# A four-layer transformer on one core: expert results scattered home inside the block turns and loaded plainly, where they were stored in sorted order and gathered at the end

## The chip, the core and the metric

The kernel runs on one core of a Trainium2 chip. The metric is device microseconds of one execution, of the slowest (here the only) core. The engines are TensorE (PE in the rows; its weight loads are PEld), VectorE (DVE), ScalarE (ACT), GpSimd (POOL) and SyncE (SP), which here issues DMAs only. A difference under about 0.3% can't be told from no change on this kernel.

## What is computed

Input x is 16 rows of 256 tokens with 128 channels (4096 tokens). Four layers follow each other; each adds an attention-like part and a feed-forward part to x, both of the same normalised x:

```python
x = L0_attn_x
xn = _layernorm(x, axis=-1)
x = x + _L0_attn_ref(xn, ...) + _L0_ffn_ref(xn, L0_ffn_Wr, L0_ffn_W1, L0_ffn_W2)
...
# _L0_ffn_ref: 8 experts, the best 2 per token, at most cap = 1280 tokens per expert
probs = jax.nn.softmax(xf.astype(jnp.float32) @ Wr, axis=-1)
topk_probs, topk_experts = jax.lax.top_k(probs, TOP_K)
for e in range(N_EXPERTS):
    ...
    h = jax.nn.relu(xe @ W1[e]) @ W2[e]
    y = y.at[idx].add(g[:, None] * h)
# _L2_ffn_ref: 8 experts, the best one per token, with biases
h1 = jnp.maximum(jnp.einsum('th,ehf->etf', xt, W1) + b1[:, None, :], 0.0)
ye = jnp.einsum('etf,efh->eth', h1, W2) + b2[:, None, :]
onehot = jax.nn.one_hot(idx, n_exp, dtype=xt.dtype)
y = jnp.einsum('te,eth->th', onehot, ye) * gate[:, None]
```

The attention of layers 0, 2 and 3 is softmax attention with 16 heads of 8 channels. Layer 1 is a linear recurrence and a mixture of 15 small experts, layer 3 has a dense gated feed-forward part. Layers 0 and 2 alone are touched by the change.

## The kernel before

**Turns.** Each layer runs first a phase A (normalise, transpose, router logits), then turns -2 to 16 (`run_turns`, L212). Turn n computes the scores and exponents of row n's 16 heads, the row maxima of row n+1 and the projections of row n+2. `turn_steps` (L119) writes the order of a turn's steps, and every engine walks that same list and does its own part of each step; nobody reorders. A step is a letter and a number: T*h* are the key scores of head *h* on PE and their exponents on ACT, S*h* the row scores for the next row and their maximum on DVE, P0 and P1 (after heads 6 and 7) the projections of the row after next, D*h* a marker after each head. Behind P1, POOL makes float16 pairs of the projections (L902, L910, L912), SP stores them packed (step K0 after head 9, `pack`, L1426), and ACT reads them back spread over the partitions into `stk` (K1 after head 12, K2 after head 15). The next turn's first scores need the first of these reads.

**Blocks.** In layers 0 and 2 each token goes to its experts only. POOL scatters the normalised token rows (tile `XN`, 32 tiles of 128 tokens) to DRAM in expert order (`sorted_x`, L942): 64 indirect DMAs in layer 0 (two choices per token), 32 in layer 2. Their spread over the turns is the table `SCATTERS`. The sorted rows make blocks of 128 tokens of one expert: 72 in layer 0, 39 in layer 2. A block is three steps of a turn: X*i* (PE transposes the block's tokens `xsb`, L636), H*i* (first matrix, L603) and Y*i* (second matrix, L611, in layer 2 also the bias, L615). Layer 0 has nine blocks in each of turns 3 to 10, layer 2 three in each of turns 1 to 13.

**Loads of blocks.** `xsb`, the weights `wb` and the result `ysb` have a ring of places: six in layer 0, three in layer 2. `load` (L1413) on SP reads the expert's number, issues the 514 KB of weights, in layer 2 a bias row, and then the 64 KB of tokens. At step Y*i* SP waits until PE has finished Y*i* (`Y_full`), loads the block that takes the same place next (i+6 or i+3), and then stores the result with a plain DMA to `sorted_y` (L1424), after DVE has copied it out of PSUM (L1309).

So in a turn of layer 2, with its steps
```
T0 S1 X0 D0 T1 S0 X1 D1 T2 S3 D2 O3 M1 T3 S2 H0 ... T8 S9 Y0 D8 V0 T9 S8 D9 V1 K0 ... T12 S13 Y1 D12 K1 ... T14 S15 Y2 D14 ...
```
the tokens of the next turn's X1 are loaded after this turn's Y1.

**Getting the results home.** From turn 11 (layer 0) or 14 (layer 2) on POOL gathers the results back in token order with indirect DMAs (L960), one per tile and choice (64 and 32), into `XN` and `XT`. DVE multiplies them by the gate and adds them to X (`combine`, L1165, with L1177, L1182 and L1185 for each tile), from turn 12 in layer 0 and turn 15 in layer 2, spread over the heads by `combined_at`. Six tiles' worth of work and the last attention output follow behind the last turn; POOL then computes 1/sqrt (L863, L864) for the next layer's phase A.

**Start.** DVE clears `wb` (L973), SP writes these zeros over all of `sorted_x` with three DMAs (L1482). Layer 0 also searches each expert's capacity threshold bit by bit, three bits a turn in turns 1 to 10 (steps C and c), and applies it in turn 11 (steps u, U).

## Time and profile before

| what | value |
|---|---|
| three timed runs | 1870.58, 1874.2, 1876.49 us; median 1874.2 us |
| the profiled execution | 1884.4 us, its span 1882.6 us |
| busy share of the span | PE 84%, PEld 54%, DVE 64%, ACT 41%, POOL 22% |
| chain that ended last, by engine | PE 58%, DVE 20%, issue 10%, POOL 6%, DMA 3% |
| mean granted TensorE clock | 0.92 of full speed |
| DMA | 145.10 MB, mean 77 GB/s |

The span is from the first instruction to the last. "Chain that ended last" follows each instruction back to what released it. In windows of the trace, a turn is counted here from the first exponent of one turn (ACT L823) to the first of the next. By that, turn 0 of layer 0 begins at 99.8 us, layer 1 at 632.0 us, layer 2 at 980.5 us (its turn 0 at 1058.3, its turn 14 at 1414.8), layer 3 at 1461.9 us.

### The profile page before, as it was taken

The page shows a single profiled execution, that of the slowest core. Times are in us where ns is not written, and L with a number is a line of the kernel's source. Part 1 is how long each engine was busy: PE and PEld are TensorE (multiplying, and loading weights), DVE is VectorE, ACT ScalarE, POOL GpSimd, SP SyncE. Part 2 cuts the span into 40 slices and gives each one's busy share as a digit, 9 for nine tenths or more (in the row PEclk, how much of TensorE's full clock was granted, in tenths as well). Part 3 has the DMA queues.
Part 4 walks back from the last instruction along what each step waited for, and adds up shares of the span by engine and source line. Part 5 has one row for each costly group of instructions (what it writes and reads, how often), then busy time and mean ns, then how long its engine had stood idle before and what let it go on. Part 6 is the DMA issues. An engine that isn't in the chain of part 4 may idle for free.

```text
span 1882.6 us, 43262 instructions
## 1 busy us (share of the span) xinstructions
PE 1580.3 (84%) x12679; PEld 1008.1 (54%) x12679; DVE 1199.1 (64%) x3418; ACT 766.5 (41%) x1715; POOL 405.3 (22%) x520
## 2 busy tenths in 40 slices
PE   5378799999878669999984698888987699999998
PEld 4123566666533558878873255555553355555554
DVE  6746455655678576676775456556567577777774
ACT  1033344454344323333330255555565144444444
POOL 2465000100367111112133400000007300000000
PEclk9997899999989679999985689999999599999999
DMA  8121666666222000000001323343332111111110
GB/s 256 41 78 61 184 197 181 180 206 180 69 71 59 1 1 1 0 0 0 0 1 36 100 77 116 123 123 117 99 107 57 39 44 46 45 45 45 45 45 10
DMA packets 136539, 145.10 MB, mean 77 GB/s; under 512 B 15176, under 2 KB 118400, under 8 KB 136192
## 3 DMA queue, kind: packets, MB, share of 16 engines
q1 hardware_dynamic: 104192, 106.20, 18.8%
q10 hardware_dynamic: 26112, 25.17, 4.5%
q0 software_dynamic: 6144, 12.60, 2.3%
q8 instruction: 48, 0.79, 0.2%
q14 instruction: 43, 0.35, 0.1%
HBM read 104.65 MB, written 39.52 MB: 77 GB/s over the span
## 4 chain that ended last, share of the span: by engine, by line
PE 58%; DVE 20%; issue 10%; POOL 6%; DMA 3%; DVEq 1%; SPq 1%; ACT 1%; ACTq 0%; POOLq 0%
PE pO L709 8%; PE pH L603 6%; PE pY L611 6%; PE pT_ L577 5%; PE pH L509 5%; DVE X L1322 4%; PE pS L656 3%; PE pT_ L575 3%; DVE mx L1288 3%; PE pS L678 3%; PE pS L542 2%; POOL sorted_x L942 2%; PE pT_ L493 2%; DVE stk L1295 2%; POOL XN L960 2%
## 5 line engine op out<-in xcount | busy, mean ns | idle before, releaser
L823 ACT ACTIVATE pex<-pT_ 128x512 f32<-128x512 f32 (+1 forms) x768 | 428.5, 562 | 565.4 <-PE pT_ L577 319.1
L1288 DVE TENSOR_REDUCE mx<-pS 128x2 f32<-128x512 f32 x512 | 346.5, 689 | 119.7 <-PE pS L554 106.8
L577 PE MATMUL pT_<-stk 32*128 32x256 f16 x1024 | 199.2, 284 | 73.3 <-DVE mx L1288 31.1
L554 PE MATMUL pS<-stk 32*128 32x256 f16 x1024 | 209.3, 292 | 22.5 <-DVEq L1032 17.5
L709 PE MATMUL pO<-pex,va 128*9 128x256 f32 (+1 forms) x3072 | 198.8, 378 | 2.0 <-ACT pex L823 2.0
L816 ACT ACTIVATE wb<-pH,b 128x256 f32<-128x256 f32 x256 | 107.5, 471 | 189.7 <-PE pH L509 189.7
L910 POOL CAST qk<-qkf 128x512 f16<-128x512 f32 x48 | 29.6, 618 | 648.7 <-DVE qkf L1261 327.7
L577 PEld LDWEIGHTS pT_<-stk 32*128 32x128 f16 x1024 | 55.1, 93 | 195.2 <-issue 80.2
L509 PE MATMUL pH<-XT,w 128*128 (+1 forms) x512 | 134.8, 386 | 0.0
L603 PE MATMUL pH<-xsT,wb 128*128 128x128 f32 x888 | 132.0, 294 | 1.8 <-ACT hbs L794 1.8
L611 PE MATMUL pY<-wb,hbs 128*128 128x128 f32 x888 | 125.3, 284 | 2.2 <-DVE ysb L1309 2.2
L603 PEld LDWEIGHTS pH<-xsT,wb 128*128 128x128 f32 x888 | 113.3, 200 | 23.7 <-issue 16.4
L828 ACT ACTIVATE xts<-pO 128x256 f32<-128x256 f32 x192 | 74.0, 385 | 123.0 <-PE pO L709 123.0
L1295 DVE SCALAR_TENSOR_TENSOR stk<-pS,stk 128x512 f16<-128x512 f32 x96 | 66.3, 691 | 85.0 <-PE pS L678 85.0
L611 PEld LDWEIGHTS pY<-wb,hbs 128*128 128x128 f32 x888 | 108.4, 192 | 18.1 <-issue 12.8
L1285 DVE TENSOR_REDUCE mx<-pS 128x1 f32<-128x128 f32 x256 | 74.1, 290 | 63.4 <-PE pS L551 47.1
L709 PEld LDWEIGHTS pO<-pex,va 128*9 128x9 f32 x3072 | 66.3, 91 | 81.2 <-issue 30.7
L942 POOL DMA_INDIRECT sorted_x<-XN,slot x96 | 93.2, 971 | 59.3 <-DVEq L1073 32.2
L1286 DVE TENSOR_REDUCE mx<-pS 128x1 f32<-128x256 f32 x256 | 105.8, 413 | 0.0
L551 PE MATMUL pS<-stk 32*128 32x256 f16 (+1 forms) x512 | 88.3, 253 | 8.2 <-DMA stk<-packed_qk 8.2
L509 PEld LDWEIGHTS pH<-XT,w 128*128 128x128 f32 x512 | 89.6, 193 | 9.9
L656 PE MATMUL pS<-XT,wq 128*128 (+1 forms) x256 | 89.1, 458 | 3.9 <-DVE qkf L1254 1.6
(191 smaller groups left out, 2791.3 us busy)
## 6 DMA issues: line engine op xcount, KB each, us to landing
wb<-in_w SPq DMA_DIRECT2D x111, 514.0 KB, 3.8
stk<-packed_qk ACTq DMA_DIRECT2D x96, 256.0 KB, 2.8
packed_qk<-qk SPq DMA_DIRECT2D x144, 128.0 KB, 2.1
xsb<-sorted_x SPq DMA_DIRECT2D x111, 64.0 KB, 3.3
sorted_y<-ysb SPq DMA_DIRECT2D x111, 64.0 KB, 3.0
sorted_x<-wb SPq DMA_DIRECT2D x3, 1536.0 KB, 12.3
X<-in_x SPq DMA_DIRECT2D x4, 512.0 KB, 6.3
w<-in_w SPq DMA_DIRECT2D x2, 1024.0 KB, 6.7
```

The costliest lines, as they stand in the source:

```text
L509: ins = pe.matmul(bank[:, half * T:(half + 1) * T], w, XT[:, bass.ts(turn.row(), T)], start=True, stop=True)
L554: return pe.matmul(bank[:, part * T:(part + 1) * T], stk[rows, side, j, part * P:(part + 1) * P], stk[rows, side, j, T:2 * T], start=True, ...
L577: return pe.matmul(bank[:, part * T:(part + 1) * T], key, stk[rows, side, j, 0:T], start=True, stop=True)
L603: ins = pe.matmul(pH[:, local % 2, f * P:(f + 1) * P], wb[:, place_, f * P:(f + 1) * P], xsT[:, ring, :], start=True, stop=True)
L611: ins = pe.matmul(pY[:, 0:P], hbs[:, ring, f * P:(f + 1) * P], wb[:, place_, FF + f * P:FF + (f + 1) * P], start=(f == 0), stop=(f == NF - ...
L656: ins = pe.matmul(bank[:, n * T:(n + 1) * T], w[:, which, :], XT[:, bass.ts(turn.row(2), T)], start=True, stop=True)
L709: ins = pe.matmul(pO[32 * g:32 * g + DH + 1, q0:T], va[:, par ^ back, kc, h, :], pex[:, h % 8, kc * T:kc * T + T - q0], start=(kc == 0), s ...
L816: ins = act.activation(hb[:, k % 4, half * T:(half + 1) * T], bank[:, half * T:(half + 1) * T], ACT.Relu, bias=b1[1][:, 2 * k + half:2 * k ...
L823: act.activation(pex[:, k % 8, 0:n], bank[:, 0:n], ACT.Exp).then_inc(s("T_free"), 1)
L942: pool.indirect_dma_start(XS, bass.IndirectOffsetOnAxis(ap=slot[:, choice, t:t + 1], axis=0), XN[:, t, :], None).then_inc(sem("sorted_out" ...
L1286: ins = dve.tensor_reduce(mx[:, 1, j, col:col + 1], bank[:, P:P + T], AX.X, ALU.max)
L1288: ins = dve.tensor_reduce(mx[:, :, j, col], bank.rearrange("p (c n) -> p c n", c=2), AX.X, ALU.max)
```

## The change

**Results.** Each sorted token row gets one element more, the row of the result buffer to which its result belongs (`XN` and `xsb` are 129 wide; rows that no token takes get a spare place of their own from a new constant). At step Y*i* DVE copies that element to `home` as an integer and the result to `ysb`; then POOL scatters `ysb` with one indirect DMA to `home_y` in token order, inside the block turns: 72 in layer 0, 39 in layer 2. The plain stores and the 96 gathers at the ends of the two layers are gone. In turn 14 SP waits for all scatters and loads the results with plain DMAs, eight groups of four tiles, 16 DMAs in layer 0 and 8 in layer 2. DVE combines from turn 14, head 6, on.

**Reloads.** A place is reloaded only after its result's scatter has landed (`homed`), and two Y steps later in SP's list: Y2 reloads Y0's place, and the last two of a turn's blocks are reloaded at the end of SP's turn.

**Places in the turns.** Layer 0 has six blocks a turn in turns 2 to 13. Its capacity search moves one turn later (turns 2 to 11), the cut to turn 12. The scatters of tokens are spread anew, and choice 0 of all tiles goes before choice 1, with a wait for all 32 to land and a copy between.

**Start.** The clearing of `wb` is gone. The sorted buffers are one per layer and filled from a constant in DRAM by five DMAs, for both layers together 111 blocks of 129 x 128 elements.

```diff
-BLOCKS_A_TURN = {0: 9, 2: 3}
-BLOCK_TURNS = {0: range(3, 11), 2: range(1, 14)}
-SCATTERS = {0: {-2: 6, -1: 13, 0: 15, 1: 15, 2: 15}, 2: {-2: 16, -1: 16}}
+BLOCKS_A_TURN = {0: 6, 2: 3}
+BLOCK_TURNS = {0: range(2, 14), 2: range(1, 14)}
+SCATTERS = {0: {-2: 8, -1: 18, 0: 19, 1: 19}, 2: {-2: 6, -1: 13, 0: 13}}
...
-SEARCH_TURNS = range(1, 11)
-CAPACITY_TURN = 11
+SEARCH_TURNS = range(2, 12)
+CAPACITY_TURN = 12
+COMBINE_FROM = {0: (14, 6), 2: (14, 6)}
+HOME_LOADS = {0: {14: range(0, 8)}, 2: {14: range(0, 8)}}
+HOMES_A_LOAD = 4
+HOME_LAG = 2
...
-        XN = sb("XN", [P, NT, P])
+        XN = sb("XN", [P, NT, P + 1])
...
+                        if kind == "Y" and l in SORTED:
+                            place_ = place_in(turn, k)[0]
+                            pool.wait_ge(s("Y_free"), PRIMED + turn.use("Y") + local + 1)
+                            settle(pool, sem("pool_settled"))
+                            pool.indirect_dma_start(
+                                YH, bass.IndirectOffsetOnAxis(ap=home[:, place_:place_ + 1], axis=0),
+                                ysb[:, place_, :], None).then_inc(sem(f"homed{place_}"), 16)
...
+                        if choice == 1 and t == 0:
+                            pool.wait_ge(sem("sorted_out"), 16 * NT)
+                            chain.link(pool.tensor_copy(XN[:, :, P], homef[:, 1, :]))
...
-            dve.memset(wb[:, :, :], 0.0).then_inc(sem("zeroed"), 1)
...
-                        dve.wait_ge(sem(f"ys_out{place_}"), PRIMED - 16 + tokens_in(turn, nth))
+                        dve.tensor_copy(home[:, place_:place_ + 1], xsb[:, place_, P:P + 1])
                         dve.tensor_copy(ysb[:, place_, :], yb[:, 0:P]).then_inc(s("Y_free"), 1)
...
+            def load_homes(l, chunks):
+                for ring in range(RING_IN):
...
+                    sp.wait_ge(sem(f"homed{ring}"), 16 * n_out)
...
+                for c in chunks:
+                    tiles = slice(HOMES_A_LOAD * c, HOMES_A_LOAD * (c + 1))
+                    for choice in range(TOPK[l]):
+                        to = XN[:, tiles, 0:P] if choice == 0 else XT_tiles[:, tiles, :]
+                        first = 1 + (choice * NT + tiles.start) * P
+                        sp.dma_start(to, YH[first:first + HOMES_A_LOAD * P, :].rearrange("(t p) e -> p t e", p=P))\
+                          .then_inc(sem(f"fetched{c}"), 16)
...
+            def refill(turn, k):
...
+                place_, nth = place_in(turn, k)
+                sp.wait_ge(sem(f"homed{place_}"), tokens_in(turn, nth))
+                load(l, place_, turn.count(per, k + ring - first))
...
-                        sp.wait_ge(s("Y_full"), PRIMED + done)
-                        if turn.loop is not None or per * turn.n - first + k + ring < BLOCKS[l]:
-                            load(l, place_, next_)
-                        store(l, place_, this)
+                    elif kind == "Y" and l in SORTED and k >= HOME_LAG:
+                        refill(turn, k - HOME_LAG)
...
+                nb = blocks_of(l, turn.n)[1]
+                for k in range(max(0, nb - HOME_LAG), nb):
+                    refill(turn, k)
```

**SP in the loop of layer 2**, from the packed stores of a turn to its reload of the second place. Names are tensors (out<-in), `[waits ...]` names the semaphores. First the kernel before, where this is the reload at Y1, then the changed kernel, where the reload of place 0 (at Y2) and that of place 1 (at the turn's end) follow each other:

```order
L1436 DMA packed_qk<-qk16 128x512 [waits L2_spread0,L2_spread1]
L1436 DMA packed_qk<-qk16 128x2x256 x2
L1451 REGISTER_ALU
L1415 ISA [waits L2_Y_full]
...
L1416 DMA wb<-in_w_2 128x1028
...
L1420 DMA xsb<-sorted_x 128x128
L1424 ISA [waits L2_Y_free]
L1424 DMA sorted_y<-ysb 128x128
```

```order
L1445 DMA packed_qk<-qk16 128x512 [waits L2_spread0,L2_spread1]
L1445 DMA packed_qk<-qk16 128x2x256 x2
L1456 ISA
L1412 ISA [waits homed0]
...
L1413 DMA wb<-in_w_2 128x1028
...
L1417 DMA xsb<-sorted_x2 128x129
L1412 ISA [waits homed1]
```

The load of tokens stood behind a wait for PE's end of Y1; it now stands behind the landing of the scatter that POOL issues after Y1.

**POOL at the start of layer 2**, turns -2, -1 and 0, before and changed:

```order
L942 DMA sorted_x<-XN,slot 9216x128 [waits places_ready]
L942 DMA sorted_x<-XN,slot 9216x128 x15
L882 COPY xtb<-XT 128x256
L942 DMA sorted_x<-XN,slot 9216x128 x8
L910 CAST qk16<-qkf 128x512 [waits L2_S_free]
L912 TENSOR_TENSOR qk16<-qkf,qk16 128x2x256 [waits L2_pool_chain]
L942 DMA sorted_x<-XN,slot 9216x128 x8
L882 COPY xtb<-XT 128x256
L910 CAST qk16<-qkf 128x512 [waits L2_S_free]
L912 TENSOR_TENSOR qk16<-qkf,qk16 128x2x256 [waits L2_pool_chain]
```

```order
L955 DMA sorted_x2<-XN,slot 4992x129 [waits places_ready]
L955 DMA sorted_x2<-XN,slot 4992x129 x5
L891 COPY xtb<-XT 128x256
L955 DMA sorted_x2<-XN,slot 4992x129 x6
L915 CAST qk16<-qkf 128x512 [waits L2_S_free]
L917 TENSOR_TENSOR qk16<-qkf,qk16 128x2x256 [waits L2_pool_chain]
L955 DMA sorted_x2<-XN,slot 4992x129 x7
L891 COPY xtb<-XT 128x256
L955 DMA sorted_x2<-XN,slot 4992x129 x6
L955 DMA sorted_x2<-XN,slot 4992x129 [waits L2_S_free]
L915 CAST qk16<-qkf 128x512
L955 DMA sorted_x2<-XN,slot 4992x129 [waits L2_pool_chain]
```

Ahead of turn -1's float16 pairs stand 12 scatters instead of 24; turn 0 has 13 that it did not have, two of them between and ahead of its pairs, five behind them.

**POOL in a block turn of layer 0** (the loop bodies), from the addition behind P1 on, before and changed:

```order
L902 TENSOR_TENSOR qkf<-qkf 128x512 [waits L0_S_free]
L244 ISA
L910 CAST qk16<-qkf 128x512 [waits L0_pool_chain]
L244 REGISTER_ALU
L912 TENSOR_TENSOR qk16<-qkf,qk16 128x2x256 [waits L0_pool_chain]
```

```order
L907 TENSOR_TENSOR qkf<-qkf 128x512 [waits L0_S_free]
L245 ISA
L915 CAST qk16<-qkf 128x512 [waits L0_pool_chain]
L245 REGISTER_ALU
L923 REGISTER_ALU [waits L0_pool_chain]
L925 DMA home_y<-ysb,home 17409x128 [waits L0_Y_free]
L917 TENSOR_TENSOR qk16<-qkf,qk16 128x2x256
```

The scatter of Y2 now stands, with its wait for DVE's copy, between the two float16 instructions; five more scatters stand elsewhere in the turn.

## Rows read from the trace of the kernel before

**Rows 1.** Windows of layer 0's turns: stretch, its length, busy (instructions) of each engine, clock, DMA share, GB/s
```profile
core 0: us, PE busy (x) PEld busy (x) DVE busy (x) ACT busy (x) POOL busy (x), PEclk, DMA share, GB/s
...
99.80:127.30 27.50, 23.03 (x151) 8.46 (x149) 14.37 (x24) 10.52 (x20) 18.16 (x20) 0.98 0.21 65
...
189.70:237.90 48.20, 37.15 (x316) 27.21 (x317) 21.62 (x59) 18.21 (x38) 3.57 (x4) 0.86 0.62 191
237.90:274.60 36.70, 34.51 (x317) 25.31 (x318) 21.68 (x59) 17.95 (x38) 3.57 (x4) 1.00 0.62 188
...
494.40:530.00 35.60, 26.39 (x179) 10.75 (x178) 25.05 (x54) 11.09 (x21) 19.25 (x20) 0.76 0.21 56
530.00:582.00 52.00, 40.79 (x345) 16.68 (x345) 44.34 (x119) 21.74 (x40) 35.87 (x38) 0.97 0.27 74
582.00:605.80 23.80, 20.30 (x162) 7.35 (x162) 19.83 (x56) 11.09 (x20) 17.22 (x19) 0.86 0.22 59
```

**Rows 2.** Timeline of PE in turn 6: start us, us, engine, line, operation, tiles
```profile
337.78 1.16 PE L603 MATMUL pH<-xsT,wb 128*128 128x128 f32 x8
338.77 1.06 PE L611 MATMUL pY<-wb,hbs 128*128 128x128 f32 x8
```

**Rows 3.** Timeline at the start: DVE's clearing and its first statistics
```profile
2.07 5.20 DVE L973 MEMSET wb<- 128x6168 f32 x1 [2.07 <-issue]
...
10.17 0.49 DVE L1182 BATCH_NORM_STATS2 st<-X 128x6 f32<-128x128 f32 x2
```

**Rows 4.** DMA issues on the page: KB each, median us to landing
```profile
sorted_x<-wb SPq DMA_DIRECT2D x3, 1536.0 KB, 12.3
X<-in_x SPq DMA_DIRECT2D x4, 512.0 KB, 6.3
```

**Rows 5.** Chain of waits at the first blocks of layer 0: start us, us, what
```profile
188.01 3.61 DMA sorted_x<-XN,slot
...
194.65 4.85 DMA xsb<-sorted_x
```

**Rows 6.** Timeline of POOL in turn 0: what it waited for
```profile
114.58 1.26 POOL L902 TENSOR_TENSOR qkf<-qkf 128x512 f32<-128x512 f32 x1 [5.06 <-DVE qkf L1254]
...
119.01 1.17 POOL L912 TENSOR_TENSOR qk<-qkf,qk 128x512 f16<-128x512 f32 x1
```

**Rows 7.** Timeline of DVE in the last turn of layer 0: two combined tiles
```profile
605.82 0.34 DVE L1177 SCALAR_TENSOR_TENSOR X<-XN,gk,X 128x128 f32<-128x128 f32 x1
...
606.75 0.32 DVE L1177 SCALAR_TENSOR_TENSOR X<-XN,gk,X 128x128 f32<-128x128 f32 x1
```

**Rows 8.** Timeline of POOL at the start of layer 2, to turn -1's float16 pairs
```profile
1019.13 1.13 POOL L942 DMA_INDIRECT sorted_x<-XN,slot  x1 [13.35 <-DVEq L1073]
...
1049.60 0.63 POOL L910 CAST qk<-qkf 128x512 f16<-128x512 f32 x1
```

**Rows 9.** Chain of waits from Y1 of one turn of layer 2 to X1 of the next
```profile
1235.66 0.09 PE pY L615
...
1237.76 2.92 DMA xsb<-sorted_x
...
1240.81 0.30 PE pH L636
```

**Rows 10.** Line L636 (steps X): what its engine sat idle for, us and times
```profile
  DMA xsb<-sorted_x: 21.3, 12
```

**Rows 11.** Windows of layer 2: two turns, then turns 2 to 13 together
```profile
1188.70:1215.20 26.50, 23.59 (x211) 13.99 (x213) 15.70 (x32) 14.44 (x36) 2.10 (x3) 0.94 0.36 111
1215.20:1239.60 24.40, 21.72 (x209) 12.79 (x209) 15.05 (x30) 14.27 (x36) 2.11 (x3) 1.00 0.38 116
1111.60:1414.80 303.20, 270.66 (x2509) 159.66 (x2509) 184.44 (x361) 172.25 (x421) 25.27 (x36) 0.97 0.37 110
```

**Rows 12.** Timeline at the end of layer 2: POOL, then DVE
```profile
1455.85 3.51 POOL L857 TENSOR_SCALAR wf<-wf 128x384 f32<-128x384 int32 x3
1460.72 1.11 DVE L986 TENSOR_SCALAR XN<-X,MV,rstd 128x128 f32<-128x128 f32 x4 [2.32 <-POOL rstd L864]
```

More of the change, by code:

```diff
@@ L458, in expert_in, with homes_in @@
             return rounds * 16 if turn.layer == 0 else rounds * 32 + 16 * before_in
-        def fetched(l, t):
-            return 16 * TOPK[l] * (t // GATHERS + 1) + (0 if l == 0 else 16 * TOPK[0] * NT // GATHERS)
+        def homes_in(l):
+            return 16 * sum(TOPK[m] for m in SORTED if m <= l)
         def used_at(turn, kind, k):
@@ L889, in take_turn @@
                     sorts = SCATTERS[l].get(turn.n, 0) if l in SORTED and turn.loop is None else 0
-                    gathers_now = GATHERS_A_HEAD[l].get(turn.n, 0) if l in SORTED and turn.loop is None else 0
-                    if gathers_now:
-                        pool.wait_ge(s("S_free"), PRIMED + turn.use("S"))
-                        pool.wait_ge(s("row_staged"), PRIMED + min(B, turn.n + 2))
                     for kind, k, local in turn.steps:
-                        if kind == ("S" if turn.n < 0 else "D") and k < sorts and turn.n > -2:
-                            scatter(1)
+                        if kind == ("S" if turn.n < 0 else "D") and sorts and turn.n > -2:
+                            scatter(sorts * (k + 1) // H - sorts * k // H)
                         if kind == "P" and k == 1:
@@ L982, in phase_a @@
                     combine(l, {}, {}, range(NT + 2), gathered=False)
+                if l in SORTED:
+                    dve.wait_ge(sem("ld_home"), full["ld_home"])
+                    chain.link(dve.tensor_copy(XN[:, :, P], homef[:, 0, :]))
                 for g in range(NT // 4):
@@ L1190, in combined_at @@
             def combined_at(l, n, h):
-                turns = B - COMBINE_FROM[l]
-                first, last = ((NT * (H * (n - COMBINE_FROM[l]) + hh)) // (H * turns) for hh in (h, h + 1))
-                return [t for t in range(first, last) if t < 2 * (B - 2)]
+                in_turns = 2 * (B - 2)
+                first_n, first_h = COMBINE_FROM[l]
+                steps, at = H * (B - first_n) - first_h, H * (n - first_n) + h - first_h
+                return range(in_turns * at // steps, in_turns * (at + 1) // steps) if at >= 0 else ()
             def row_stats(c_, tile):
@@ L1279, in take_turn @@
                     elif kind == "D":
-                        if l in SORTED and turn.n >= COMBINE_FROM[l]:
+                        if l in SORTED and turn.loop is None:
                             combine(l, final, stats, combined_at(l, turn.n, k))
@@ L1379, in take_turn @@
                             settle(dve, sem("dve_settled"))
+                if l == 0 and turn.n == LOOPS[0][0] - 1:
+                    tc.pad(SEARCHES_A_TURN * MARKS_A_SEARCH)
                 tc.leave()
@@ L1419, in load @@
                     sp.dma_start(wb2[:, ring, :], d["b2_2"][bass.ds(e, 1), :]).then_inc(sem(f"w_in{ring}"), 16)
-                sp.dma_start(xsb[:, ring, :], XS[bass.ts(k, P), :]).then_inc(sem(f"xs_in{ring}"), 16)
-            def store(l, ring, k):
-                sp.wait_ge(sem(f"L{l}_Y_free"), PRIMED + k + 1)
-                sp.dma_start(YS[bass.ts(k, P), :], ysb[:, ring, :]).then_inc(sem(f"ys_out{ring}"), 16)
+                sp.dma_start(xsb[:, ring, :], XS[l][bass.ts(k, P), :]).then_inc(sem(f"xs_in{ring}"), 16)
+            def load_homes(l, chunks):
+                for ring in range(RING_IN):
+                    n_out = sum(len(range(ring, BLOCKS[m], IN_FLIGHT[m])) for m in SORTED
+                                if m <= l and ring < IN_FLIGHT[m])
+                    sp.wait_ge(sem(f"homed{ring}"), 16 * n_out)
+                rows = HOMES_A_LOAD * (chunks[-1] + 1) // 2
+                sp.wait_ge(sem(f"L{l}_row_staged"), PRIMED + rows)
+                for c in chunks:
[5 more added lines that the diff above has]
+                          .then_inc(sem(f"fetched{c}"), 16)
             def pack(turn, s):
@@ L1437, in pack @@
                       .then_inc(s("packed"), 16)
+            def refill(turn, k):
+                l = turn.layer
+                ring, per = IN_FLIGHT[l], BLOCKS_A_TURN[l]
+                first = per * BLOCK_TURNS[l][0]
+                if turn.loop is None and per * turn.n - first + k + ring >= BLOCKS[l]:
+                    return
+                place_, nth = place_in(turn, k)
+                sp.wait_ge(sem(f"homed{place_}"), tokens_in(turn, nth))
+                load(l, place_, turn.count(per, k + ring - first))
             def sp_turn(turn):
@@ L1443, in sp_turn @@
                 ring, per = IN_FLIGHT.get(l, 0), BLOCKS_A_TURN.get(l, 0)
+                if l in SORTED and turn.loop is None and turn.n in HOME_LOADS[l]:
+                    load_homes(l, HOME_LOADS[l][turn.n])
                 for kind, k, local in turn.steps:
@@ L1446, in sp_turn @@
                         pack(turn, s)
-                    elif kind == "Y" and l in SORTED:
-                        first = per * BLOCK_TURNS[l][0]
-                        place_ = place_in(turn, k)[0]
-                        done, next_, this = (turn.count(per, k + i - first) for i in (1, ring, 0))
-                        sp.wait_ge(s("Y_full"), PRIMED + done)
-                        if turn.loop is not None or per * turn.n - first + k + ring < BLOCKS[l]:
-                            load(l, place_, next_)
-                        store(l, place_, this)
+                    elif kind == "Y" and l in SORTED and k >= HOME_LAG:
+                        refill(turn, k - HOME_LAG)
                     elif kind == "w":
```

76 lines of the change are left out of this document (32 added, 44 removed).

## The prediction, made before the changed kernel was run

> **What bounds the kernel now.** I read the windows of the turns first, since the layers have different limits, then the chain of waits inside one turn of each kind, then what POOL and SP stand behind. In layer 0 PE bounds the nine-block turns: 34.5 of 36.7 us busy at a clock of 1.00 [rows 1]. The turns without blocks are bound by a loop of latency instead: P1, DVE, POOL's pairs, packed store, read into `stk`, next turn. In turn 0, POOL gets P1's result at 114.58 and ends the pairs at 120.2, and the next turn begins at 127.3 [rows 1, 6]. Turn 3 is 11.5 us longer than the turns after it, since PE waits for the first blocks. In layer 2 the turns take 24.4 to 26.5 us with 21.7 to 23.6 us of PE [rows 11], and the chain of waits runs through one reload: PE ends Y1 at 1235.75, SP issues the tokens' load at 1237.76, it lands 2.92 us later, and the next turn's X1 starts at 1240.81 [rows 9]. Steps X waited for that DMA 12 times, 21.3 us in all [rows 10], the first loads of layer 0 among them. So this path has no slack, and the change lengthens it.
>
> The sum is made against the profiled execution (1884.4 us, span 1882.6); the median of the timed runs is 10.2 us lower, and I carry the difference over to it.
>
> **Start: 0.** The clearing costs 5.20 us of DVE, and the statistics start at 10.17 us, behind it [rows 3]. Without it they can start when the first quarter of x has landed, some 6 us [rows 4]: 4 us gained. Three more token scatters stand ahead of turn -1's pairs (8 + 9 instead of 6 + 8) at 1.265 us each (from 1019.13 to 1049.60 are 24 of them and a copy) [rows 8]: 3.8 us lost, as POOL is what turn 0 waits for. Filling the sorted buffers moves 7.3 MB from DRAM to DRAM, not 4.7 MB from SBUF. The three DMAs of 1.5 MB before landed 12.3 us after their issue with about two and a half in the queue [rows 4], so some 5 us each; 7.3 MB at that pace take 24 us from 29 us on, hidden up to the first scatter near 68 us. At half that pace, since it reads DRAM as well, they end near 77 and cost 9 us. I take the hidden case: the source is long rows.
>
> **Layer 0, turns 0 to 2.** In turn 0 POOL idles 5.06 us before P1's result [rows 6]. It now has 18 scatters, a copy, and a wait for all 32 rows of choice 0 between the previous pairs and this one, where 13 stood: 5 x 1.265 plus a landing of 3.61 [rows 5] less the issue's own 0.96 plus 0.4 us is 9.4, less 5.06: +4.3. Turn 1's 17 scatters just fit; I take 28.5, 1 us over turn 0's present 27.5, for its lower clock. Turn 2 has the first blocks; its last token scatter ends 3 us into the turn, where before it ended 0.7 us ahead of turn 3, so the 11.5 us wait grows by 3.8.
>
> **Six blocks a turn.** H and Y of a block take some 0.99 us each, H by its distance from Y [rows 2], X about 0.25, so three blocks fewer are 6.7 us less: 36.7 to 30.0, and with a little more waiting 30.5. The bound from the other side is the loop of latency. The scatter of Y2 between the pairs delays them by about 1.9 us, so `stk` lands 13 to 15 us after P1, where PE has some 14 us of work: up to 32.5 us a turn. I take 30.5, since the loads of weights are thinner than in rows 1's 0.62 of DMA. The cut to capacity in turn 12 stalls PE as it does in turn 11, 35.6 us against 26.0 for each of the next two, of which some 7.5 are DVE's and the rest clock [rows 1]. So turn 14 starts at 99.8 + 31.8 + 28.5 + (30.5 + 11.5 + 3.8) + 10 x 30.5 + 38 = 549, not 582.0: **-33**.
>
> **Layer 0's end: +5.5.** A combined tile costs DVE 0.93 us [rows 7]. 28 tiles were spread over four turns, seven in turn 14, and now stand in 26 steps: 10.8 in the last ten heads of turn 14, 17 in turn 15. DVE was busy 19.83 of 23.8 us [rows 1] and now bounds these heads: +3 in turn 14, +2 behind turn 15. The loads (4.2 MB) start about 4.4 us into turn 14 and bring the first group near 8.5, DVE wants it near 7 to 8: +0.5. Layer 1 is untouched but starts 27 us earlier.
>
> **Layer 2's start: -7.7.** 24 scatters stood ahead of turn -1's pairs, from 1019.13 to 1049.60 [rows 8], and PE waited for them; 12 do now: -14.7 (12 x 1.265, less what P1 itself needs). Two of the 13 scatters of turn 0 get between the pairs: +2.5. The last one lands about when turn 1 begins, then come SP's loads: +4.5.
>
> **Layer 2, turns 2 to 13: +62.** The reload of X1's place now waits for: DVE's integer copy and its result copy (0.45 us), POOL's start (0.1 to 0.2), and the scatter from issue to landing. The one scatter whose landing the chain shows took 3.61 us [rows 5]; the plain token load, 2.92 [rows 9], is the bound below. That is 3.5 to 4.2 us per turn, 4.1 taken, with nothing to hide it: X1 stands at head 1, and all 16 heads' work behind it on PE is in order. SP's part (1236 to 1237.76) remains as it is, now behind the landing. 12 reloads x 4.1 = 49. Behind such stalls the granted clock drops: the turn at 0.94 took 2.1 us longer than that at 1.00, and the stretch has 0.97 now [rows 11]. At 0.94 throughout it would be 12.6 more (I take 13), at 0.91 25, without a drop 0.
>
> As to the scatter's price, the Trainium skill, "DMA: Bandwidth & Descriptors", section "Latency and other measured facts", gives a DMA a fixed cost of about 2 us and a software-issued one about 1 us to its first byte. By that estimate a scatter lands after some 3.0 us, not 3.61, and the 49 would be 42. The trace does not show a lone scatter's landing; that of rows 5 had others ahead of it.
>
> The same page, section "How a descriptor splits into AXI transactions", says that a piece that doesn't start on 256 bytes costs extra transactions, which the new rows of 516 bytes mostly don't. No run here shows it; by it each token load moves more slowly, and the 49 would be up to 5 more.
>
> **Layer 2's end: -3.** POOL's gathers ran on to 1455.85, then came 3.51 us of weights for layer 3 and the 1/sqrt, for which DVE waited 2.32 us at 1460.72 [rows 12]. With POOL free, phase A starts some 5 us earlier; DVE's denser combining costs 2.
>
> **Sum.** 0 - 33 + 5.5 - 7.7 + 62 - 3 = +24: 1884.4 becomes 1908, the median 1898 us (+1.3%), slower.
>
> **Rivals.**
> A, faster: the reload is cheap. The scatter's landing costs 2.9, the clock stays at 0.97, and layer 0 gains its full 33 with turns of 30: 12 x 3.5 = 42, sum -38 - 5 + 42 = -1, and with half of the wait taken up in PE's present idle time (2.7 us of 24.4 [rows 11]) -17: 1857 to 1873. For it: that idle time exists. Against: most of it lies behind X1, not between Y1 and X1. It decides below 3 us per turn. If the reload were wholly hidden, 1836.
> B, slower still: the clock falls to 0.91 or the six-block turns are bound by the latency loop, not PE (32.5 x 10 = +20): 1910 to 1930. For it: Y2's scatter between the pairs; layer 0's turn 3, behind the first wait, ran at 0.86 [rows 1]. Against: the nine-block turns held 1.00.
> C: the DRAM-to-DRAM fill is slow, +9: 1907, inside the forecast's range. For it: it reads what it writes; against: nothing waits for it before 68 us.
> D: the change doesn't do what it says, since the last scatters aren't in place by turn 14 and DVE waits for the loads: +5, no more, as layer 0's and layer 2's last blocks are done in turn 13.
>
> **Chances.** Forecast with C and D (1880 to 1915) 0.56, A 0.24, B 0.20. A lies half beyond 0.3% on the fast side. 0.3% (5.6 us) is about what this kernel's measurement can tell from no change. Faster 0.14, same 0.12, slower 0.74. The range that leaves out 2 in 10 is 1864 to 1930.
>
> **What would show it.** Right: in layer 2's turns X1 idles 4 to 5 us for the token load, turns of 29 to 31 us, turns 2 to 13 at 355 to 370 instead of 303.2; layer 0's block turns near 30.5 with PE over 0.9 busy, turn 14 near 550; layer 1 starting near 605; POOL's pairs of layer 2's turn -1 some 15 us nearer its first scatter. Wrong: X1 idle under 2 us (the scatter's landing or the path misjudged), block turns of 32 us with PE idle at head 0 for `stk` (B), PE idle before the first scatter (C).

## The result, and the profile after

The changed kernel takes **1934.2 us** (median of 8 runs, 1932.1 to 1940.9) against 1873.6 for the kernel before (8 runs beside them, 1869.8 to 1884.3). The ratio is 1.032, with a 95% interval of 1.030 to 1.035. It is slower, as forecast, but by 60.6 us where 24 were forecast, and outside the range (1864 to 1930). The profiled execution took 1934.23 us, with a span of 1932.3, so 49.7 us of span were added to that of before.

These are the windows of the stretches that answer to [rows 1, 11, 12]. The columns are as in rows 1.

```profile
core 0: us, PE busy (x) PEld busy (x) DVE busy (x) ACT busy (x) POOL busy (x), PEclk, DMA share, GB/s
101.20:130.10 28.90, 22.70 (x149) 8.13 (x149) 14.29 (x24) 10.48 (x19) 22.03 (x25) 0.92 0.22 66
130.10:157.40 27.30, 21.74 (x173) 8.47 (x171) 15.74 (x30) 10.87 (x20) 21.80 (x24) 0.88 0.28 82
157.40:205.90 48.50, 34.33 (x265) 22.14 (x266) 21.64 (x62) 15.37 (x32) 10.90 (x12) 0.76 0.44 141
205.90:506.70 300.80, 270.82 (x2379) 181.65 (x2378) 195.93 (x559) 135.82 (x289) 84.13 (x90) 0.97 0.48 146
406.80:439.00 32.20, 29.06 (x266) 19.75 (x267) 21.88 (x63) 15.10 (x33) 9.36 (x10) 1.00 0.52 151
339.10:372.90 33.80, 30.66 (x266) 20.36 (x267) 21.90 (x63) 15.12 (x32) 9.36 (x10) 0.95 0.47 144
506.70:546.00 39.30, 32.88 (x265) 21.23 (x266) 25.34 (x68) 15.07 (x33) 9.30 (x10) 0.87 0.43 125
575.10:629.00 53.90, 38.82 (x307) 14.31 (x307) 47.25 (x169) 22.55 (x41) 11.37 (x18) 0.86 0.32 85
1287.50:1318.00 30.50, 23.81 (x210) 13.42 (x209) 15.56 (x33) 14.38 (x35) 4.92 (x6) 0.89 0.31 94
1098.90:1471.10 372.20, 287.52 (x2508) 162.48 (x2508) 187.21 (x397) 172.80 (x420) 61.53 (x73) 0.89 0.31 92
...
1471.10:1552.40 81.30, 61.25 (x410) 26.11 (x410) 56.26 (x205) 27.34 (x50) 18.33 (x27) 0.79 0.19 55
```

In order, these are turns 0, 1 and 2 of layer 0, its turns 3 to 11 together, two single six-block turns of them, turn 12, the end of layer 0, one turn of layer 2, turns 2 to 13 of layer 2 together, and the end of layer 2. Set against before, the 49.7 us split like this:

| stretch | before | after | difference |
|---|---|---|---|
| start to turn 14 of layer 0 | 582.0 | 575.1 | -6.9 |
| turn 14 to layer 1 | 50.0 | 53.9 | +3.9 |
| layer 1 and the start of layer 2, to its turn 2 | 479.6 | 469.9 | -9.7 |
| layer 2, turns 2 to 13 | 303.2 | 372.2 | +69.0 |
| layer 2, turn 14, to layer 3 | 87.3 | 81.3 | -6.0 |
| layer 3 | 380.5 | 379.9 | -0.6 |

The large term is layer 2, and the chain of waits shows why, from Y1 of one turn to X1 of the next. It answers to [rows 9] (start us, us, what).

```profile
1156.74 0.09 PE pY L624
...
1156.92 0.29 DVE ysb L1304
...
1158.00 4.54 DMA home_y<-ysb,home
...
1163.51 0.34 SPq L1413
...
1164.51 2.86 DMA xsb<-sorted_x
...
1167.51 0.45 PE pH L645
```

From Y1's end at 1156.83 to X1 are 10.68 us, where [rows 9] have 5.06. The 5.6 us between them are DVE's copies (0.38), POOL's start (0.79 from the copy's end at 1157.21) and the scatter from issue to landing, 4.54. SP's part from then on is 1.97 us (2.01 before), and the token load 2.86 (2.92 before), both unchanged. Over turns 2 to 13 PE sat idle 51.9 us ahead of steps X for that load; in the same turns of before it did so for 3.7 us. A second wait is new there, for the read of `stk` (us in total, times, longest):

```profile
PE pH L645 <- DMA xsb<-sorted_x: 51.9, 13, 4.8
...
PE pT_ L586 <- DMA stk<-packed_qk: 10.6, 9, 2.6
```

All of PE's idle time in the stretch grew by 52.1 us: 48.2 for X and 10.6 for `stk`, less some 7 of other waits, above all for DVE. PE's busy time there also grew, by 16.9 us (287.52 against 270.66), at a granted clock of 0.89 where rows 11 have 0.97. The two add up to the 69.0.

### The profile page after: what moved, and what is told of

Its sections match the earlier page's. It is cut to its first block, busy times and chain, and to the rows that moved or that the text cites. A ratio compares the mean times of both kernels' runs of the same rounds, so it can differ in the third digit from the quotient of the medians.

```text
span 1932.3 us, 43301 instructions
## 1 busy us (share of the span) xinstructions
PE 1583.1 (82%) x12615; PEld 1007.2 (52%) x12615; DVE 1205.0 (62%) x3530; ACT 759.9 (39%) x1715; POOL 421.7 (22%) x536
## 4 chain that ended last, share of the span: by engine, by line
PE 56%; DVE 21%; issue 11%; DMA 6%; POOL 3%; SPq 1%; DVEq 1%; ACT 1%; POOLq 0%; ACTq 0%
PE pO L718 8%; PE pH L612 6%; PE pT_ L586 6%; PE pY L620 5%; DVE X L1317 4%; PE pH L518 4%; DVE mx L1283 3%; PE pS L665 3%; PE pT_ L584 3%; PE pS L687 3%; POOL sorted_x L955 2%; DMA xsb<-sorted_x 2%; PE pS L551 2%; DMA home_y<-ysb,home 2%; PE pT_ L502 2%
## 5 line engine op out<-in xcount | busy, mean ns | idle before, releaser
L925 POOL DMA_INDIRECT home_y<-ysb,home x111 | 108.8, 981 | 641.8 <-DVE ysb L1304 355.2
L718 PE MATMUL pO<-pex,va 128*9 128x256 f32 (+1 forms) x3072 | 210.7, 396 | 2.0 <-ACT pex L832 2.0
L620 PEld LDWEIGHTS pY<-wb,hbs 128*128 128x128 f32 x888 | 107.5, 191 | 27.3 <-issue 21.2
L955 POOL DMA_INDIRECT sorted_x<-XN,slot x96 | 93.0, 969 | 63.6 <-DVEq L1067 32.2
L645 PE MATMUL pH<-ident,xsb 128*128 128x128 f32 x111 | 36.3, 343 | 71.0 <-DMA xsb<-sorted_x 71.0
```

The costliest lines, as they stand in the source:

```text
L620: ins = pe.matmul(pY[:, 0:P], hbs[:, ring, f * P:(f + 1) * P], wb[:, place_, FF + f * P:FF + (f + 1) * P], start=(f == 0), stop=(f == NF - ...
L718: ins = pe.matmul(pO[32 * g:32 * g + DH + 1, q0:T], va[:, par ^ back, kc, h, :], pex[:, h % 8, kc * T:kc * T + T - q0], start=(kc == 0), s ...
L925: pool.indirect_dma_start(YH, bass.IndirectOffsetOnAxis(ap=home[:, place_:place_ + 1], axis=0), ysb[:, place_, :], None).then_inc(sem(f"ho ...
L955: pool.indirect_dma_start(XS[l], bass.IndirectOffsetOnAxis(ap=slot[:, choice, t:t + 1], axis=0), XN[:, t, :], None).then_inc(sem("sorted_o ...
```

## The experiments

Line numbers in a profile shift by a few where an edit adds lines; the tiles' names don't. Each heading says which kernel the edit is made to.

**1. Six places in layer 2** (changed kernel). The same blocks, loads and scatters, but a place is reloaded a whole turn before it is needed.

```diff
-IN_FLIGHT = {0: 6, 2: 3}
+IN_FLIGHT = {0: 6, 2: 6}
+PER_TURN = {0: 6, 2: 3}
 (BLOCKS is rounded to PER_TURN, so it stays 39 in layer 2)
```

> The changed kernel with six buffer places instead of three in layer 2, so that a place is reloaded a whole turn before its block is transposed; the same blocks, scatters and loads. Theory P (the path from Y1 through the result copy, the scatter's landing, SP and the token load to X1 is what made turns 2 to 13 of layer 2 69 us longer, 372.2 for 303.2): no wait of X for tokens in these turns, clock back to 0.97 or more, the stretch at 285 to 303 us, the whole at 1850 to 1868 us. Rival T (it is the traffic of the scatters and of the 516-byte rows, or DVE's two copies, that slows the turns whenever they run): X still waits or PE's other waits grow, stretch at 350 or more, the whole at 1912 or more.

It took 1871.7 us (10 runs), 0.999 of the kernel before (0.996 to 1.001). The changed kernel's 60.6 us were gone, and 1.9 more (1934.2 less 1871.7 is 62.5). The windows of turns 2 to 13:

```profile
1103.80:1411.90 308.10, 273.30 (x2508) 158.54 (x2508) 186.63 (x397) 170.24 (x420) 61.56 (x73) 0.97 0.35 105
```

372.2 became 308.1, with as many scatters (POOL 61.56 against 61.53 us) and the same rows of 516 bytes. No step X of these turns waited for its tokens. So it was the path, not the traffic: theory P, and rival T falls. The whole was 4 us over the range that I had given, because the stretch didn't get below 303. What held it up was `stk`, which was late in ten of the twelve turns (12.4 us of PE's waits). This is the chain of waits in one of them:

```profile
1174.80 0.98 POOL home_y L926
1175.78 0.62 POOL qk L916
...
1178.73 2.07 DMA packed_qk<-qk
1180.81 0.02 issue
1180.83 4.46 DMA stk<-packed_qk
```

POOL's pairs (`qk`) stand behind Y0's home scatter, and the read of `stk`, whose median over all turns is 2.7 us, took 4.46 on this chain, beside a refill (SP issued its weights at 1180.63). Experiment 6 takes that up.

**2. The reload waits for the copy alone** (changed kernel, three places in layer 2).

```diff
+                if l == 2:
+                    sp.wait_ge(sem(f"L{l}_Y_free"), PRIMED + turn.count(per, k + 1 - first))
+                else:
+                    sp.wait_ge(sem(f"homed{place_}"), tokens_in(turn, nth))
...
+                        if l == 2:
+                            dve.wait_ge(sem(f"homed{place_}"), tokens_in(turn, nth) - 16)
                         dve.tensor_copy(home[:, place_:place_ + 1], xsb[:, place_, P:P + 1])
```

> The changed kernel with three places in layer 2, whose reload waits for DVE's result copy alone and no longer for the scatter's landing; the wait for the landing moves to DVE, ahead of its copies into the same place one turn later. Theory P: the landing (some 2.3 to 4.5 us) and POOL's start (1.1 us) leave the path, the two DVE copies (0.35 us) and the load remain: X1 waits 0.5 to 1.5 us a turn, stretch of turns 2 to 13 at 305 to 325, the whole at 1866 to 1888 us. Rival L (the token load itself, or SP's issue behind other DMAs, is the longer part): X1 still waits over 2.5 us, stretch over 340, the whole over 1903.

1911.7 us (4 runs, ratio 1.017, 1.012 to 1.022), above the range given for theory P. Turns 2 to 13 took 342.4 us, as rival L said, but X1 waited less than the 2.5 us that it asked for: 0.8 to 2.5 us a turn, 19.9 us in all against 51.9. Without the landing on the path the stretch was 30 us shorter, not the whole 69. SP's own queue shows what was left:

```profile
1303.69 1.35 SPq L1447 DMA_DIRECT2D packed_qk<-qk  x3
1306.57 0.37 SPq L1415 DMA_DIRECT2D wb<-in_w  x1
1307.14 0.30 SPq L1418 DMA_DIRECT2D wb<-in_b  x1
1307.63 0.35 SPq L1419 DMA_DIRECT2D xsb<-sorted_x  x1
1309.06 0.34 SPq L1415 DMA_DIRECT2D wb<-in_w  x1
1309.58 0.28 SPq L1418 DMA_DIRECT2D wb<-in_b  x1
1310.06 0.35 SPq L1419 DMA_DIRECT2D xsb<-sorted_x  x1
```

DVE's copy of Y1 ended at 1307.15, and X1 of the next turn started at 1313.84. The change had also moved the refills two steps Y later in SP's program (`HOME_LAG`), behind the packed store: the first of these three groups is place 0's refill, and it holds SP until 1307.98, so that Y1's own load is issued at 1310.06, 0.9 us later than SP's usual 2.0 us behind the copy. It then took 3.65 us to land, where [rows 9] have 2.92. With the copies (0.4) that is the 2 us. In the kernel before, the first refill stands ahead of the store. I had costed the scatter's landing and not this move: with the landing on the path it is hidden (in the chain above, SP had issued place 0's refill by 1158.9 and waited until 1162.5), and it comes out when the landing is gone.

**3. Nine blocks a turn in layer 0** (changed kernel; turns 3 to 10, the search's turns and layer 0's token scatters as before).

```diff
-BLOCKS_A_TURN = {0: 6, 2: 3}
-BLOCK_TURNS = {0: range(2, 14), 2: range(1, 14)}
+BLOCKS_A_TURN = {0: 9, 2: 3}
+BLOCK_TURNS = {0: range(3, 11), 2: range(1, 14)}
```

> The changed kernel with layer 0's blocks nine a turn in turns 3 to 10, as in the kernel before, everything else as changed. Theory S (six blocks a turn gain little, since PE no longer covers DVE's answers and its clock falls behind each such wait: 33.4 us a turn measured): turn 14 of layer 0 near 582 to 586 instead of 575, the whole 5 to 12 us longer than the changed kernel, 1939 to 1946. Rival H (the home scatters cost layer 0 its gain, and cost nine-block turns as much): nine-block turns at 39 to 40 us instead of 36.7, turn 14 near 605, the whole near 1960.

1969.7 us (4 runs, ratio 1.049, 1.045 to 1.054): rival H, and more of it than it said. The stretch of seven nine-block turns, and PE in one of them:

```profile
234.40:522.90 288.50, 252.88 (x2207) 186.30 (x2207) 155.19 (x477) 126.37 (x266) 85.99 (x91) 0.96 0.53 160
...
431.62 0.35 PE L645 MATMUL pH<-ident,xsb 128*128 128x128 f32 x1 [2.87 <-DMA xsb<-sorted_x]
```

41.2 us a turn, where nine-block turns without home scatters take 36.6. X waits for tokens once a turn there, 2.5 to 3.5 us, and the clock is 0.96 instead of 1.00. So in layer 0 too the scatter ahead of the reload has a price, 4.6 us a turn where layer 2 pays 5.8 (69.0 over 12 turns), and six blocks a turn are what hides it: in turns 3 to 11 of the changed kernel no step X waited for that load. The re-tiling is worth 35 us over this version, and the reloads' time is most of it: 4.6 us over the seven turns shown are 32.

**4. Six blocks a turn without home scatters** (kernel before; turns 2 to 13, search and capacity one turn later, token scatters 16 in each of four turns, gathers at two a head in turns 14 and 15).

```diff
-BLOCKS_A_TURN = {0: 9, 2: 3}
-BLOCK_TURNS = {0: range(3, 11), 2: range(1, 14)}
+BLOCKS_A_TURN = {0: 6, 2: 3}
+BLOCK_TURNS = {0: range(2, 14), 2: range(1, 14)}
```

> The kernel before (plain stores of results, gathers behind) with layer 0's blocks six a turn in turns 2 to 13; its gathers then stand two a head in turns 14 and 15, so the end of layer 0 is slower by construction, 10 to 20 us; only the block turns are to be read. Theory S: the six-block turns take 32 to 34 us here too, with clock 0.95 in most. Rival H (the scatter of Y2 between POOL's pairs, or DVE's home copy, makes them 33.4): 30 to 31 us here, clock 1.00.

1914.0 us (one run; its end of layer 0 is slower by construction, and by more than I said). Turns 3 to 11 together, then one turn at 0.95 and one at 1.00:

```profile
212.60:514.60 302.00, 272.92 (x2377) 184.00 (x2378) 191.20 (x505) 136.06 (x288) 32.16 (x36) 0.95 0.49 145
381.30:415.10 33.80, 30.47 (x265) 20.39 (x265) 21.24 (x56) 15.11 (x32) 3.57 (x4) 0.95 0.49 144
448.90:481.00 32.10, 28.79 (x265) 19.52 (x264) 21.23 (x56) 15.08 (x32) 3.57 (x4) 1.00 0.50 151
```

33.6 us a turn without a single home scatter, 33.4 with them. As theory S had it, a six-block turn is that long by itself, and Y2's scatter between the pairs is not the reason. Rival H falls for six-block turns.

**5. Layer 2's token scatters spread, alone** (kernel before).

```diff
-SCATTERS = {0: {-2: 6, -1: 13, 0: 15, 1: 15, 2: 15}, 2: {-2: 16, -1: 16}}
+SCATTERS = {0: {-2: 6, -1: 13, 0: 15, 1: 15, 2: 15}, 2: {-2: 6, -1: 13, 0: 13}}
```

> The kernel before with one part of the change alone: layer 2's 32 token scatters stand 6, 13, 13 over turns -2, -1, 0 instead of 16, 16, 0. Theory: POOL's pairs of turn -1 come some 15 us nearer the first scatter, two scatters get between the pairs of turn 0, the first blocks come later; by the changed kernel's profile (turn 2 of layer 2 started 12.7 us earlier, 3 of them inherited) the start of layer 2 gains 7 to 12 us: 1863 to 1868 us. Rival: in the changed kernel that gain came from something else (its shorter clearing, its earlier weights), then within 3 us of the kernel before.

1867.9 us (10 runs), ratio 0.995 (0.993 to 0.997): 7.7 us gained, at the lower edge of what was expected, and the part of the change that explains its faster start of layer 2.

**6. Home scatters behind the pairs** (six-place version). Where a result's scatter would come between P1's result and the two float16 instructions, POOL issues it behind them.

```diff
                         if kind == "Y" and l in SORTED:
-                            place_ = place_in(turn, k)[0]
-                            pool.wait_ge(s("Y_free"), PRIMED + turn.use("Y") + local + 1)
+                            results.append((k, local))
+                        while results and not halves:
+                            block, use = results.pop(0)
+                            place_ = place_in(turn, block)[0]
+                            pool.wait_ge(s("Y_free"), PRIMED + turn.use("Y") + use + 1)
```

> The six-place version, with the home scatters that fall between P1's result and POOL's float16 pairs (Y0 in layer 2, Y2 in layer 0) put behind the pairs on POOL. Theory: in the six-place version the pairs of layer 2 began 3.4 to 5.9 us behind DVE's P1, for the wait for Y0's copy, 0.79 us and the scatter's 0.98, and `stk` was then late (waits of 0.7 to 2.7 us a turn, clock 0.97): without that, turns 2 to 13 of layer 2 at 292 to 302 us instead of 308.1, layer 0's turns 3 to 11 unchanged within 0.3 us each, the whole at 1856 to 1866 us. Rival: `stk` is late because its read shares the DMA engines with the refills of the extra places, which start at the same time; then no more than 3 us are gained.

1862.1 us (5 runs, ratio 0.992, 0.989 to 0.995). Turns 3 to 11 of layer 0, then turns 2 to 13 of layer 2:

```profile
206.50:517.10 310.60, 277.93 (x2377) 186.53 (x2378) 199.45 (x559) 136.04 (x288) 83.47 (x90) 0.94 0.47 141
1109.40:1398.90 289.50, 261.86 (x2508) 155.06 (x2508) 185.64 (x397) 169.94 (x420) 61.14 (x73) 1.00 0.38 112
```

Layer 2's turns came to 24.1 us each at a clock of 1.00, 18.6 us off the stretch and a little more than expected. No wait of PE for `stk` is left in these turns, where the six-place version had 12.4 us. So it was POOL's order, though the refills still share the DMA engines. Layer 0 was not unchanged: its turns rose from 33.4 to 34.5. Eight of the nine took 34.2 to 34.3, with 3.4 to 3.6 us of waits for DVE instead of 2.8 to 3.2; why is not shown. Experiment 9 undoes it there.

**7. The search ahead of the row's steps** (six-place version). In layer 0 the steps C and c stand right behind D instead of behind J, V and P.

> The six-place version, with the steps of layer 0's search (C and c) put right behind D of their head instead of behind the row's steps J, V, P. Theory S (six-block turns are long because PE waits for DVE, 1.06 us at C1 in head 5 above all, and its granted clock falls behind that wait): C1's wait falls to 0.5 us or less, the low stretches of 3.4 us go from most of these turns, turns 3 to 11 at 31.5 to 32.3 us instead of 33.4, the whole 8 to 15 us shorter, 1857 to 1864 us. Rival: the wait moves to J's readers or to the next maximum, and the clock stays at 0.95: within 4 us of the six-place version.

1868.6 us (10 runs, ratio 0.997, 0.994 to 1.000), 3.1 us less than the six-place version, which is within the scatter of the two: the rival. PE's wait of 1.06 us at C1 became two, of 0.83 at C1 and 0.40 at J1, the count at C2 got one of 0.72, and turns 3 to 11 stayed at 33.3. Moving an answer of DVE's ahead of another only changes which of them PE waits for.

**8. Six places in layer 2, alone, and with experiment 5's scatters** (kernel before). Both edits are above.

> The kernel before with six places instead of three in layer 2 and nothing else. It tells what the change as a whole is worth once neither kernel waits for layer 2's tokens. Theory: the kernel before loses 12 short waits for tokens in layer 2 (0.5 us each) and a little clock, so 4 to 9 us are gained, 1865 to 1870 us, and the changed design with six places (1871.7) is no better. Rival: its waits only move to `stk`, no gain, 1872 to 1876, and then the changed design is level with it.

> The kernel before with six places in layer 2 and with layer 2's token scatters at 6, 13, 13; nothing of the home scatters and nine blocks a turn in layer 0. If the two gains (12.9 and 7.7 us at the medians) are of separate places, they add: 1855 us. If both shorten the same wait ahead of turn 2, 1860 or more.

The first took 1862.8 us (5 runs, ratio 0.992, 0.989 to 0.995), better than the theory had it. Its turns 2 to 13 of layer 2:

```profile
1102.50:1391.70 289.20, 262.02 (x2509) 155.07 (x2509) 183.85 (x361) 169.94 (x421) 25.27 (x36) 1.00 0.37 111
```

303.2 became 289.2, of which 8.6 are PE's busy time at a full clock (262.02 against 270.66). The second took **1850.8 us** (4 runs, ratio 0.986, 0.984 to 0.989). The two gains, 12.9 and 7.7, would give 1855; they add, and slightly more, which is within the scatter of the medians.

**9. Pairs first in layer 2 alone** (version of experiment 6, in layer 0 back to Y2's scatter between the pairs).

```diff
-                        while results and not halves:
+                        while results and not (halves and l == 2):
```

> The version with Y0's home scatter behind the pairs, but in layer 2 alone; in layer 0 Y2's scatter stands between the pairs again. Theory: layer 0's turns 3 to 11 go from 34.5 back to 33.4 us a turn (seven or more us in all), layer 2 stays at 289 to 290 us: the whole at 1854 to 1860. Rival: layer 0's longer turns there came with the draw of one execution, then 1860 to 1864.

**1850.1 us** (4 runs, ratio 0.986, 0.983 to 0.989), below the range given. Turns 3 to 11 of layer 0, then turns 2 to 13 of layer 2:

```profile
206.10:505.70 299.60, 270.34 (x2377) 181.24 (x2378) 195.93 (x559) 135.98 (x289) 84.25 (x90) 0.97 0.48 146
1098.40:1387.90 289.50, 261.86 (x2509) 155.05 (x2509) 185.76 (x397) 170.06 (x421) 61.23 (x73) 1.00 0.38 112
```

So the changed design, with a deeper ring and the pairs in front, beats the kernel before by 25 us. But the kernel before with the same ring and experiment 5's scatters stands level with it (1850.8): home scatters and six blocks a turn together are worth nothing measurable. No run has the one without the other at that level.

**10. A thinner search, and a thicker X** (version of experiment 9, each by itself). In the first, the compare and the sum of a search step go over one token tile of 32, so that its thresholds are other numbers. In the second, every X of layer 0 is issued twice.

```diff
-    cmp_[:, :, :], key[:, :, :] ... cnt[:, :], cmp_[:, :, :]
+    cmp_[:, :, 0:1], key[:, :, 0:1] ... cnt[:, :], cmp_[:, :, 0:1]
...
+                        if l == 0:
+                            pe.transpose(pH[:, local % 2, 0:P], xsb[:, place_, 0:P], ident[:, :])
                         pe.transpose(pH[:, local % 2, 0:P], xsb[:, place_, 0:P], ident[:, :]).then_inc(s("H_full"), 1)
```

> As the version before it (pairs in front in layer 2), with the compare and the sum of layer 0's search over one token tile of 32, so that a step costs DVE some 0.6 us less; the search's thresholds are then other numbers. Theory S (PE waits for DVE in six-block turns and its clock falls behind it): C1's wait of 1.06 us falls to some 0.5, turns 3 to 11 at 31.0 to 32.3 with clock 1.00 in most. Rival (the six-block turn is bound by the loop over `stk`, or its length has nothing to do with DVE's answers): 33.4 as before.

> The same version with every step X of layer 0 issued twice on PE (the same result written twice): 1.7 us of PE work more in each six-block turn. If the turns are long because PE works too thinly for the full clock, the clock comes back to 1.00 and the turns stay at 33.0 to 34.0; if PE's work simply adds, 35 us a turn; if something else bounds the turn, 33.4 with the clock still 0.95.

1842.4 and 1853.3 us (one run each, so the whole times say little). Turns 3 to 11 of layer 0, the thinner search first:

```profile
201.80:492.90 291.10, 269.06 (x2377) 180.93 (x2378) 183.19 (x560) 135.84 (x289) 83.98 (x90) 0.97 0.49 151
...
203.80:504.40 300.60, 276.26 (x2431) 185.90 (x2432) 195.57 (x559) 135.85 (x288) 84.25 (x90) 0.97 0.47 146
```

With some 0.5 us less of DVE's work in each search step (12.7 us over 27 of them), a turn fell from 33.3 to 32.3, PE's idle time over the nine turns from 29.3 to 22.0 us, and the wait at C1 from 1.07 to 0.59. One stretch alone wouldn't carry this: layer 0's block turns are the same program in the changed kernel and in experiments 1, 2 and 9, and turns 3 to 11 took 300.8, 306.4, 310.2 and 299.6 us there. But the turns fell level by level, from 32.2 to 31.3 at a clock of 1.00 and from 33.8 to 32.8 at 0.95. With 54 more transposes PE was busy 5.9 us longer (not the 15 I had counted from an X's duration) and the stretch grew by 1.0 only. So in a six-block turn PE isn't the bound throughout: it has some 3 us of waits for DVE, shorter answers take time off, and added PE work mostly falls into those waits. The clock stayed at 0.97 in both, so neither showed that thin work is what lowers it; the theory's second half isn't borne out, and what lowers it stays open.

A row of the changed kernel says the same without any edit. Turn 13 of layer 0 has six blocks, but no search:

```profile
546.00:575.10 29.10, 28.42 (x260) 18.88 (x260) 17.86 (x41) 14.91 (x33) 9.33 (x10) 1.00 0.37 110
```

It took 29.1 us, with 0.5 us of waits for DVE. Experiment 4 has it too: 29.1 us, without a home scatter. So without the search a six-block turn is shorter than the forecast's 30.5, and most of what makes the others 32.2 to 33.8 comes with the search's steps. Turn 13 differs in one more thing: it has fewer loads (a DMA share of 0.37 instead of 0.48).

## Why the prediction was wrong, point by point

**The mechanism of layer 2 was right, and so was its size**: +62 forecast, +69 found. The idle time of X for the token load grew by 48 us (49 forecast), PE's busy time at the lower clock by 17 (13). The forecast had no term for `stk`, which PE waited 10.6 us for; experiment 6 shows, in the six-place version, that this comes of the pairs standing behind Y0's scatter. About 7 us less of other waits hid it in the sum. The parts of a turn's 4.1 were off in ways that cancelled: POOL starts 0.79 us after the copy, not 0.1 to 0.2; the landing was 4.54 us in the chain shown, with a weight load in flight, where I took 3.61 from [rows 5]; and a part of the longer path went by while PE waited for `stk` (1.95 us in the turn of the chain). So that the term came out near its size is partly luck. Experiment 1 shows that the path is the cause. The prediction also read [rows 10] as waits of PE alone; they count its weight loads too, and PE's matmuls of X waited 14.1 us in all, of which 3.7 in turns 2 to 13 of layer 2.

The wider rows of 516 bytes cost nothing on the path. The load took 2.86 us in the chain (2.92 before), and where the ring is deep its median landing in layer 2's turns is 3.5 us (experiment 9) against 3.0 with rows of 512 (experiment 8, without home scatters), at stretches of 289.5 and 289.2 us.

On the Trainium skill's fixed costs ("DMA: Bandwidth & Descriptors", "Latency and other measured facts"), by which a scatter would land after 3.0 us: the trace has a minimum of 2.2, medians of 2.3 in layer 0's block turns and 3.1 in layer 2's, and up to 4.8 in all. The estimate is near the median of layer 2, but what the chain pays is the loaded one, 4.54.

**The step that failed is "Six blocks a turn"**, 30.5 us; it was 33.4. Nine such turns and turn 13 took 329.9 us instead of 305: 25 of the miss. Three terms make it up. First, three blocks are worth less than 6.7 us: in two turns at a clock of 1.00, PE is busy 34.51 us with nine blocks [rows 1] and 29.06 with six, so 5.5. I had priced X by its duration, which overlaps its neighbours' (experiment 10: 0.11 us of busy time for each X more, not 0.25), and H and Y by one distance in one place; where the rest of the 1.2 us lies isn't shown. Second, PE's idle time grows from 2.2 us a turn to 3.1 in those two turns, and its waits for DVE from 1.8 to 2.9; that less work then stands between a question and its answer fits, but only the answers' length was tested (experiment 10). The widest is C1's. Here is that wait, then all waits for the search's counts in one turn of before and one of the changed kernel:

```profile
315.55 0.38 PE L629 MATMUL pS<-cnt,onesm 128*128 128x8 f32 x2 [1.06 <-DVE mx L1283]
...
L620 PE MATMUL pS<-cnt,onesm 128*128 128x8 f32 x6 | 1.0, 232 | 0.6 <-DVE mx L1288 0.6
...
L629 PE MATMUL pS<-cnt,onesm 128*128 128x8 f32 x6 | 1.0, 232 | 1.1 <-DVE mx L1283 1.1
```

I had costed only "a little more waiting". Third, six of the nine turns were of the slower kind, 33.8 us at 0.95 in the window above instead of 32.2 at 1.00; a seventh, turn 3, took 33.5 at 1.00, with 1.25 us of waiting for `stk`, which PE waited for in no other of them. Rival B named the size of this (32.5) but gave it a wrong cause, the loop over `stk` with Y2's scatter in it: experiment 4 has the same turns without the scatter, and experiment 10 shows that DVE's answers to the search are part of it. Why the clock is lower in six of them stays open. I had also set B's two halves, the slow turns and the low clock in layer 2, against each other and against the forecast. They came together, and 0.89 in layer 2 was below B's 0.91.

**The offset** of 10.2 us between the profiled execution and the median was carried over, and shouldn't have been. Experiments 5 and 8 contain layer 0 of the kernel before unchanged, and in all three executions its turn 14 starts at 575.3 to 579.0, not 582.0: the profiled execution of before had a longer turn 2 (32.9 us against 28.0 to 29.1). So 3 to 7 of the 10.2 us lay in turns that the change replaces; where the rest lay isn't shown. The changed kernel's profile lies on its median. That is 10 of the 36 us by which I was short. It also means that layer 0 gained nothing that can be told: turn 14 starts at 575.3 to 582.0 in four executions of its old program and at 575.1, 577.3 and 583.0 in three of the new (the changed kernel, experiments 1 and 2).

**The rest.** Start: 0 forecast, +1.4 found; the statistics start at 5.87 us and the first scatter at 68.0 instead of 71.6, and three more scatters take it back, as worked out. The fill from DRAM ended at 56.4 us, 12 us before the first scatter, so rival C falls. Turns 0 and 1: 28.9 and 27.3 instead of 31.8 and 28.5. Turn 2: 48.5 instead of 45.8. Turn 12: 39.3 instead of 38. Layer 0's end: +3.9 (+5.5 forecast). Layer 2's start: -9.7 (-7.7), and experiment 5 shows the part that does it. Layer 2's end: -6.0 (-3). Rival A falls: the reload wasn't cheap. Rival D: no wait of DVE for the results shows among these terms. The forecast of direction stands on layer 2, and that held.

## What to carry to other kernels

A buffer's reload must wait for everything that reads the buffer's place, and a scatter that is put in between adds its start, its landing under load, and the issuing queue's order to that path; if the ring is as deep as one turn's use, all of it falls on the next turn. Deepen the ring first: here that alone was worth 62 us to the changed kernel and 13 to the one before, and beside a deeper ring the new design was worth nothing over the old. When work is taken out of a turn of an engine that seems to be the bound, take the saving from two whole turns, not from one instruction's duration or distance, and count the waits that this work had been covering.

## What the runs showed of the hardware that I had not expected

POOL's indirect DMA begins 0.78 to 0.81 us after the end of the copy that it waits for in 107 of 111 cases of the changed kernel. Its landing varies from 2.2 to 4.8 us where the trace has it, the longest with others in flight. And short waits went with a lower clock: in the kernel before, layer 2's turns 2 to 13 had a granted clock of 0.97 with PE idle ahead of X for its loads 3.7 us in all, 0.3 to 0.9 in eight of the turns, and 1.00 when the ring was deeper, 8.6 us of PE's busy time less for the same instructions. Which wait lowers the clock isn't shown: turn 4 had the longest, 0.87 us, and stayed at 1.00, and turn 10 had none for a load and ran at 0.93.
